# Covariance roots in 14 rounds, one linear layer for two in the last stage, and another order at the start of two attentions

## The chip, the cores and the metric

The kernel runs on one core of a Trainium2 chip. The metric is device microseconds of an execution of the whole program. The engines are TensorE (PE; its weight loads are PEld), VectorE (DVE), ScalarE (ACT), GpSimd (POOL) and SyncE (SP), which issues the DMAs. Each works through its own instructions in order and waits on semaphores.

## What is computed

The input x has 16 images of 128 channels and 32 x 32 pixels. Four layers follow each other:

```
a: qkv = qkv_w x + qkv_b; 8 heads of 16; x += proj(softmax(q k / sqrt(128)) v)
w: covariances of x and of a style tensor in 8 groups of 16 channels;
   x = style^(1/2) content^(-1/2) (x - mean) + style mean
c: group norm, spatial gate; 8 heads of 16 ("S") and 2 heads of 64 ("D");
   silu(ff_w1 [standard, multi] + b1) ff_w2^T + b2, then out_w, out_b,
   group norm, + residual
d: q, k of 16, v of 128 on the result; gamma * softmax(q k) v + x
```

The reference takes the roots of the covariances by eigenvectors.

## The kernel before, in words

The program is a row of stages, each with its own blocks of instructions for every engine: a setup (the constants land in mats_sb and vecs_sb, lines 1861 and 1862), attention a (`attend`), the statistics of style and x, `whiten`, `gate`, attention c (`attend` again, with D heads), and `closing`, which holds the feed-forward's end, the normalisation and attention d.

**An attention** goes over 16 images. Where everything starts, VectorE first writes constants (line 584: four large writes into the key stacks; then vs, negm, wide), then small ones (593 to 607), then takes "reach" (line 628 and 632): in a the maximum of |x|, in c a bound known beforehand. TensorE sums it up (443), GpSimd takes a root (380 to 384), and VectorE makes scale factors (639 to 645) and GpSimd the shift. With these ScalarE evicts q and k (546), GpSimd splits them into two halves of 16 bits (370, 372), SP stores them (286) and loads them again into the stacks (299, twelve DMAs), which waits for the four constant writes (`const_ready`). TensorE waits for all constants at its very first instruction.

For each image and group of heads there are "pair" blocks: TensorE multiplies 128 queries by 1024 keys (468; D heads 476) and VectorE takes the maximum (670). 32 of them make an S group, 16 a D group. Then "lowest" (678) negates the maxima, "turn" transposes them (482), splits them (687, 689), and SP loads them into rows of the stacks (307, four DMAs). Only then come the score blocks with queries and keys turned around (492; 498 and 502 for D), ScalarE's exp (568), and the product with the values (517).

The order of work on every engine comes from `timetable`: each step gets a time in slots, one image of c is 48 slots (16 a group), and the sorted list is what each engine follows. For image 0 of c the pairs of the first group end 5.35 slots ahead of its scores. The next image's q and k products have the times -20.62 and -17.56. Score banks are a ring of three (`st`), maxima have two double banks (`mr`).

**The roots** (`whiten`) are coupled Newton-Schulz rounds for both covariances at once, 24 of them in a loop on TensorE and VectorE: z y of both (964), VectorE forms t = 0.75 - 0.25 z y (939), TensorE forms y t and t z with each product taken twice and added, transposed and not (970, 971), and VectorE copies all four (942).

**The last stage** (`closing`) has its own list, `closing_steps`, with 8 slots an image; the first linear layer is placed 32 slots ahead of an image's scores. Its steps: load (1417, 1418), silu (tanh on ScalarE 1583, u and the product s on VectorE 1661, 1666), w2 (1514, evicted to f2 at 1588), w3 (1517, evicted to fin at 1593), statistics (1001, 1002), group (1520, 1014 to 1020), factors (1026 to 1031), hb (1599), z (1682), its maximum (1688), q and k (1526, evicted to qkf at 1607), split (1477, 1479), stack loads (1429), pairs (1538, maxima 1720), lowest (1725), turn (1543), scores (1550), exp (1617), values (1563), sums of exp on GpSimd (1488, 1491). w2, w3, q k and scores share the ring of three banks. Between the two linear layers there is no nonlinear function.

## Time and profile before

| what | us |
|---|---|
| median of 3 runs | 4781.82 (4778.2 to 4788.98) |
| profiled execution | 4782.51, span 4780.5 |
| PE busy | 4213.2 (88%) |
| DVE busy | 3652.2 (76%) |
| ACT busy | 3126.6 (65%) |
| POOL busy | 1552.7 (32%) |

By the order of time stage a ends near 1505, the statistics near 1597, the roots at 1705, the gate at 1920, stage c at 4132. A busy PE isn't PE at its peak, since matmuls are pipelined and their ends are modelled. In the rows, a matmul of 32-bit operands is two instructions ("x2"). An idle time in brackets stands ahead of the instruction, with what ended it.

### The profile page before, as it was taken

What the parts mean: (1) busy time and instruction counts of PE and PEld (TensorE: products, weight loads), DVE (VectorE), ACT (ScalarE), POOL (GpSimd) and SP (SyncE); (2) the same over time, 40 slices, a digit from 0 to 9 for tenths busy, and PEclk for the clock granted to TensorE, in tenths of its full rate; (3) what the DMA queues carried; (4) which work ended last, traced back from release to release, by engine and by line L of the source; (5) the groups of instructions that cost most, each with busy time, mean ns of one, the idle gap of its engine ahead of it and who ended that gap; (6) DMA issues with size and microseconds to landing.
All of it is one profiled execution on the core that took longest, in us unless ns stands there. A gap on an engine that the chain in (4) does not pass through costs nothing. (4 is left out here: it accounts for less than half of the span.)

```text
span 4780.5 us, 69363 instructions
## 1 busy us (share of the span) xinstructions
PE 4213.2 (88%) x25808; PEld 1243.2 (26%) x25808; DVE 3652.2 (76%) x4203; ACT 3126.6 (65%) x5565; POOL 1552.7 (32%) x862
## 2 busy tenths in 40 slices
PE   3999999999995777499999999999999999588888
PEld 1222222222222633122222222222222222123332
DVE  6999999999992357677777777777777777278874
ACT  1888888888885235177777777777777777234443
POOL 1111011011110023133334444444433343446666
PEclk7999999999998987599999999999999999789999
DMA  2222323223222134112112212121111110112211
GB/s 53 57 55 58 69 46 74 56 46 72 55 44 65 44 115 163 53 35 48 46 43 46 48 37 48 43 48 35 40 48 48 46 33 18 47 60 71 68 55 56
DMA packets 144278, 261.91 MB, mean 55 GB/s; under 512 B 58192, under 2 KB 58192, under 8 KB 143824
## 3 DMA queue, kind: packets, MB, share of 16 engines
q1 hardware_dynamic: 143952, 257.61, 21.3%
q8 instruction: 199, 3.26, 0.3%
q14 instruction: 127, 1.04, 0.1%
HBM read 155.13 MB, written 85.13 MB: 50 GB/s over the span
## 5 line engine op out<-in xcount | busy, mean ns | idle before, releaser
L670 DVE TENSOR_REDUCE c_mx<-banks 128x2 f32<-128x1024 f32 x1280 | 1525.3, 1220 | 352.2 <-PE banks L468 190.1
L568 ACT ACTIVATE c_e<-banks 128x512 f32<-128x512 f32 x2560 | 1388.0, 595 | 585.7 <-PE banks L502 323.0
L670 DVE TENSOR_REDUCE a_mx<-banks 128x2 f32<-128x1024 f32 x1024 | 1208.6, 1218 | 75.7 <-PE banks L468 65.9
L568 ACT ACTIVATE a_e<-banks 128x512 f32<-128x512 f32 x2048 | 1110.9, 595 | 178.9 <-PE banks L492 156.8
L517 PE MATMUL banks<-a_e,a_vs 128*32 128x512 f32 x4096 | 546.4, 605 | 0.2 <-ACT a_e L568 0.2
L517 PE MATMUL banks<-c_e,c_vs 128*32 128x512 f32 x4096 | 545.8, 605 | 0.0
L415 POOL TENSOR_TENSOR c_esum<-c_e,c_esum 128x1024 f32<-128x1024 f32 x224 | 527.1, 2353 | 36.6 <-ACT c_e L568 11.2
L468 PE MATMUL banks<-a_stack 48*128 48x512 f16 x2048 | 390.6, 390 | 74.1 <-DVE a_mx L670 22.9
L492 PE MATMUL banks<-a_stack 50*128 50x512 f16 x2048 | 399.6, 387 | 49.2 <-ACT a_e L568 35.3
L492 PE MATMUL banks<-c_stack 50*128 50x512 f16 x2048 | 398.5, 386 | 42.1 <-ACT c_e L568 35.8
L468 PE MATMUL banks<-c_stack 48*128 48x512 f16 x2048 | 382.2, 392 | 39.8 <-DVE c_mx L670 19.8
L412 POOL TENSOR_TENSOR c_esum<-c_e,made 128x1024 f32<-128x1024 f32 x32 | 60.5, 1892 | 677.1 <-ACT c_e L568 677.1
L1563 PE MATMUL banks<-d_e,d_vd 128*128 128x512 f32 x512 | 267.7, 648 | 11.0 <-issue 10.1
L517 PE MATMUL banks<-c_e,c_vd 128*64 128x512 f32 x1024 | 275.9, 617 | 0.1
L380 POOL TENSOR_TENSOR a_parted<-a_reach,a_over 128x1 f32<-128x1 f32 x16 | 3.0, 190 | 838.9 <-DVE a_reach L652 838.9
L492 PEld LDWEIGHTS banks<-c_stack 50*128 50x128 f16 x2048 | 98.5, 93 | 583.0 <-ACT c_e L568 555.6
L492 PEld LDWEIGHTS banks<-a_stack 50*128 50x128 f16 x2048 | 99.3, 93 | 569.4 <-ACT a_e L568 546.3
L498 PE MATMUL banks<-c_dparts 64*128 64x512 f16 x1536 | 208.3, 376 | 2.0 <-ACT c_e L568 2.0
L468 PEld LDWEIGHTS banks<-c_stack 48*128 48x128 f16 x2048 | 97.0, 94 | 429.9 <-DVE c_mx L670 269.2
L1617 ACT ACTIVATE d_e<-banks 128x512 f32<-128x512 f32 x256 | 137.9, 592 | 105.7 <-PE banks L1550 105.2
L476 PE MATMUL banks<-c_dparts 64*128 64x512 f16 x1536 | 203.0, 376 | 0.0
L1720 DVE TENSOR_REDUCE d_mx<-banks 128x2 f32<-128x1024 f32 x128 | 155.9, 1219 | 39.5 <-PE banks L1538 39.5
(320 smaller groups left out, 4640.7 us busy)
## 6 DMA issues: line engine op xcount, KB each, us to landing
a_stack<-q_halves SPq DMA_DIRECT2D x96, 128.0 KB, 4.3
a_stack<-k_halves SPq DMA_DIRECT2D x96, 128.0 KB, 7.2
c_stack<-q_halves SPq DMA_DIRECT2D x96, 128.0 KB, 4.3
c_stack<-k_halves SPq DMA_DIRECT2D x96, 128.0 KB, 7.0
a_res<-in_x SPq DMA_DIRECT2D x16, 512.0 KB, 4.1
a_xin<-in_x SPq DMA_DIRECT2D x16, 512.0 KB, 8.7
q_halves<-a_parts SPq DMA_DIRECT2D x16, 512.0 KB, 2.9
k_halves<-a_parts SPq DMA_DIRECT2D x16, 512.0 KB, 3.8
```

Source lines behind the costliest of these rows:

```text
L412: nc.gpsimd.tensor_tensor(dst, src, nought, ALU.add).then_inc(esum_done, 1)
L415: nc.gpsimd.tensor_tensor(dst, src, dst, ALU.add).then_inc(esum_done, 1)
L468: mm = nc.tensor.matmul(slot[:, h, :], stack[0][p][rows, two, queries], stack[1][p][rows, two, keys], start=True, stop=True)
L476: mm = nc.tensor.matmul(slot[:, h, :], dparts[0][p][rows, a, queries], dparts[1][p][rows, c, keys], start=(t == 0), stop=(t == 2))
L492: nc.tensor.matmul(bank_of(n - 1 + h), stack[1][p][rows, two, keys], stack[0][p][rows, two, queries], start=True, stop=True).then_inc(st_f ...
L498: nc.tensor.matmul(bank_of(n - 1 + h), dparts[1][p][rows, c, keys], dparts[0][p][rows, a, queries], start=(t == 0), stop=False)
L517: mm = nc.tensor.matmul(po[width * h:width * h + width, :], v, src[:, h, :], start=(kc == 0), stop=(kc == KC - 1), skip_group_check=True, ...
L568: nc.scalar.activation(e[q % 4][:, 2 * i + h, :], bank_of(n - 1 + h), ACT.Exp).then_inc(st_free, 1)
L670: nc.vector.tensor_reduce(mx[j % 2][:, :, i, qc, half], slot[:, :, :], AX.X, ALU.max).then_inc(mr_free, 1)
L1563: mm = nc.tensor.matmul(po, vd[p][:, kc, :], e[block_of(b, half, kp) % 8][:, c, :], start=(kc == 0), stop=(kc == KC - 1), skip_group_check ...
L1617: nc.scalar.activation(e[q % 8][:, c, :], bank_of(n - 1 + c), ACT.Exp).then_inc(st_free, 1)
L1720: nc.vector.tensor_reduce(mx[p][:, qc, :], slot[:, :, :], AX.X, ALU.max).then_inc(mr_free, 1)
```

## The change

In `whiten` the rounds get factors of their own from a recurrence (`root_factors`) and are unrolled; the two covariances have banks and semaphores of their own, and ScalarE copies where VectorE did. In the setup the product of w2 and out_w and the bias carried through it are made once (w23, b23); `closing` has one step w23 in the place of w2 and w3, with load and silu three slots later. In both attentions VectorE makes the small constants, reach and scale factors first and writes the buffer constants right behind them; TensorE waits for constants at its first pair. Image 0 of a is loaded in the setup. In c the first image's S groups take their maxima in two halves of the queries, each with its own lowest, turn and DMAs (eight for four), and scores wait for their half's maxima; that image's pairs get new times.

```diff
-ROOT_STEPS = 24
+LEAST_ROOT, TOP_SHARE, CLOSE = 1e-4, 0.65, 1e-6
...
-               dsum=11.93, proj=(25.58, 31.69))}
+               dsum=11.93, proj=(25.58, 31.69), first=((-11.0, -3.0), (-3.0, 5.0), (5.0, 12.5), (12.5, 19.5), (19.5, 25.5)))}
+
+
+def in_halves(mixed, b, g):
+    return mixed and b == 0 and g < 2
...
+            if in_halves(mixed, b, g):
+                for half in range(2):
+                    chunks, (begin, end) = (KC // 2 * half, KC // 2 * half + KC // 2), place["first"][2 * g + half]
+                    for i in range(16):
+                        add(begin + (end - begin) * i / 16, "pair", b, g, i // 2 % 2, chunks[0] + i // 4, i % 2)
+                    add(end + place["lowest"], "lowest", b, g, *chunks)
+                    add(end + place["turn"], "turn", b, g, *chunks)
+            else:
+                for i in range(16 * group.twos):
+                    if mixed and b == 0:
+                        begin, end = place["first"][4]
+                        when = begin + (end - begin) * i / 16
...
+                if mixed and b == 0:
+                    until = place["first"][4][1]
+                add(until + place["lowest"], "lowest", b, g, 0, KC)
+                add(until + place["turn"], "turn", b, g, 0, KC)
...
-        xin = sb("xin", [P, N])
+        xin, x_loaded = (sb("xin", [P, N]), sem("x_loaded")) if early is None else early
...
-                if kind == "load":
+                if kind == "load" and not (b == 0 and early):
...
+                        at_once, size = (twos, twos * KC) if end - begin == KC else (1, end - begin)
                         for h in range(2):
-                            for row, part in ((64 * h + 48, top), (64 * h + 49, low)):
-                                sp.dma_start(stack[0][p][row:row + 1, first:first + twos, :],
-                                             part[2 * KC * h:2 * KC * h + 2 * KC, :]).then_inc(smax_ready, 16)
+                            for i in range(0, twos, at_once):
+                                src = slice((twos // at_once * h + i) * size, (twos // at_once * h + i + 1) * size)
+                                for row, part in ((64 * h + 48, top), (64 * h + 49, low)):
+                                    sp.dma_start(stack[0][p][row:row + 1, first + i:first + i + at_once, P * begin:P * end],
...
-            pe.wait_ge(const_ready, 7 + 2 * mixed)
+            first_pair = next(step for step in steps if step[0] == "pair")
             for step in steps:
                 kind, b = step[:2]
                 p = b % 2
+                if step == first_pair:
+                    pe.wait_ge(const_ready, 7 + 3 * mixed)
                 if step in mr_n:
...
-                    if (half, kc, i) == (0, 0, 0):
-                        pe.wait_ge(smax_ready, smax_n(b, g))
+                    if (kc, i) == (0, 0):
+                        pe.wait_ge(smax_ready, smax_n[maxima_of(b, g, half)])
...
+            def constants():
+                for p in range(2):
+                    for h in range(2):
+                        nc.vector.memset(stack[1][p][64 * h + 32:64 * h + 64, :, :], STEP).then_inc(const_ready, 1)
...
+                if mixed:
+                    for h in range(2):
+                        mm = nc.vector.memset(sel[64 * h:64 * h + 2, :], STEP)
+                    mm.then_inc(const_ready, 1)
...
                     nc.vector.scalar_tensor_tensor(out=factor[b % 2][:, 1, 0:n_s], in0=over[:, 1:1 + n_s], scalar=REACH, in1=turned[:, 0:n_s],
                                                    op0=ALU.mult, op1=ALU.min).then_inc(factored, 1)
+                    if b == 0:
+                        constants()
...
+def root_factors():
+
+    low, high, out = LEAST_ROOT, 1.0, []
+    while high - low > CLOSE:
+        top = max(((high * high + high * low + low * low) / 3.0) ** 0.5, TOP_SHARE * high)
+        raw = [s * (3.0 * top * top - s * s) for s in (low, high, top)]
+        b = 2.0 / (raw[2] + min(raw[:2]))
+        out.append((3.0 * top * top * b, b))
+        low, high = b * min(raw[:2]), b * raw[2]
+    return out
+
...
+    factors, gain, take = root_factors(), 1.0, []
+    for first, third in factors:
+        take.append(-gain * gain * third / first)
+        gain *= first / 2.0
+    last = len(factors) - 1
...
+        p_trace, p_end = [shared["bank_pairs"][2][:, i, :] for i in range(2)]
+        p_t, p_yz = [[shared["bank_pairs"][n][:, i, 0:2 * P] for i in range(2)] for n in range(2)]
...
-            with dve.Fori(0, ROOT_STEPS) as k:
-                dve.wait_ge(zy_made, k + 1)
+            for k in range(last + 1):
                 for s in range(2):
-                    nc.vector.scalar_tensor_tensor(out=t[:, s, :], in0=p_t[:, P * s:P * s + P], scalar=-0.25, in1=three[:, :],
-                                                   op0=ALU.mult, op1=ALU.add).then_inc(t_ready, 1)
-                dve.wait_ge(yz_made, k + 1)
-                nc.vector.tensor_copy(yz[:, :, :, :].rearrange("p s y c -> p (s y c)"), p_yz[:, :]).then_inc(yz_ready, 1)
+                    dve.wait_ge(zy_made[s], k + 1)
+                    nc.vector.scalar_tensor_tensor(out=t[:, s, :], in0=p_t[s][:, 0:P], scalar=take[k], in1=M["ident"],
+                                                   op0=ALU.mult, op1=ALU.add).then_inc(t_ready[s], 1)
             dve.wait_ge(product, 1)
             dve.wait_ge(root_ready, 1)
-            nc.vector.tensor_scalar(move, p_end[:, 0:P], root[:, :], None, ALU.mult).then_inc(moved, 1)
+            nc.vector.tensor_scalar(move, p_end[:, 0:P], root[:, :], gain * gain, ALU.mult, ALU.mult).then_inc(moved, 1)
...
+        @block.scalar
+        def _(act):
+            for k in range(last + 1):
+                for s in range(2):
+                    act.wait_ge(yz_made[s], k + 1)
+                    nc.scalar.activation(yz[:, s, :, :].rearrange("p y c -> p (y c)"), p_yz[s], ACT.Copy).then_inc(yz_ready[s], 1)
...
-            pe.wait_ge(first_ready, 1)
-            with pe.Fori(0, ROOT_STEPS) as k:
-
-                pe.wait_ge(yz_ready, k + 1)
+            for k in range(last + 1):
                 for s in range(2):
-                    mm = nc.tensor.matmul(p_t[:, P * s:P * s + P], yz[:, s, 1, :], yz[:, s, 0, :], start=True, stop=True)
-                mm.then_inc(zy_made, 1)
-                pe.wait_ge(t_ready, k * 2 + 2)
+                    pe.wait_ge(yz_ready[s], k + 1)
+                    nc.tensor.matmul(p_t[s][:, 0:P], yz[:, s, 1, :], yz[:, s, 0, :], start=True, stop=True).then_inc(zy_made[s], 1)
                 for s in range(2):
+                    pe.wait_ge(t_ready[s], k + 1)
                     for part in range(2):
-                        dst, m = p_yz[:, P * (2 * s + part):P * (2 * s + part) + P], yz[:, s, part, :]
+                        dst, m = p_yz[s][:, P * part:P * part + P], yz[:, s, part, :]
                         nc.tensor.matmul(dst, m, t[:, s, :], start=True, stop=False)
                         mm = nc.tensor.matmul(dst, t[:, s, :], m, start=False, stop=True)
-                mm.then_inc(yz_made, 1)
-            pe.wait_ge(yz_ready, ROOT_STEPS + 1)
+                    mm.then_inc(yz_made[s], 1)
+            for s in range(2):
+                pe.wait_ge(yz_ready[s], last + 2)
...
-        add(start - 37, "load", b)
-        add(start - 34, "silu", b)
+        add(start - 34, "load", b)
+        add(start - 31, "silu", b)
         for half in range(2):
-            add(start - 32 + half + PIECE, "w2", b, half)
-            add(start - 29 + half + PIECE, "w3", b, half)
...
+                if kind == "w23":
                     pe.wait_ge(s_ready, b + 1)
-                    nc.tensor.matmul(bank_of(n), M["c_w2"], half_of(s[p], step[2]), start=True, stop=True).then_inc(st_full, 1)
-                if kind == "w3":
-                    pe.wait_ge(st_free, st_n["w2", b, step[2]])
-                    nc.tensor.matmul(bank_of(n), M["c_out"], half_of(f2[p], step[2]), start=True, stop=True).then_inc(st_full, 1)
+                    nc.tensor.matmul(bank_of(n), w23, half_of(s[p], step[2]), start=True, stop=True).then_inc(st_full, 1)
...
-                    if b > 1:
-                        act.wait_ge(st_full, st_n["w3", b - 2, 1])
-                    act.wait_ge(st_full, st_n[step])
-                    nc.scalar.activation(half_of(f2[p], step[2]), bank_of(st_n[step]), ACT.Identity, bias=V["c_ff_b2"]).then_inc(st_free, 1)
-                if kind == "w3":
+                if kind == "w23":
                     if b > 1:
                         act.wait_ge(z_ready, b - 1)
                     act.wait_ge(st_full, st_n[step])
-                    nc.scalar.activation(half_of(fin[p], step[2]), bank_of(st_n[step]), ACT.Identity, bias=V["c_out_b"]).then_inc(st_free, 1)
+                    nc.scalar.activation(half_of(fin[p], step[2]), bank_of(st_n[step]), ACT.Identity, bias=b23).then_inc(st_free, 1)
...
                 sp.dma_start(vt[:, :], vecs).then_inc(constants_loaded, 16)
+                sp.dma_start(early[0][:, :], x[0]).then_inc(early[1], 16)
...
+                nc.tensor.matmul(folded, M["c_w2"], M["c_out"], start=True, stop=True).then_inc(product_made, 1)
+                nc.tensor.matmul(carried, M["c_out"], V["c_ff_b2"], start=True, stop=True).then_inc(product_made, 1)
...
+                dve.wait_ge(product_made, 2)
+                nc.vector.tensor_copy(w23, folded).then_inc(setup_made, 1)
+                dve.wait_ge(product_made, 3)
+                nc.vector.tensor_tensor(b23, carried, V["c_out_b"], ALU.add).then_inc(setup_made, 1)
```

## Rows read from the trace of the kernel before

**Rows 1.** Busy time by stretches: us; PE, PEld, DVE, ACT, POOL busy; PEclk, DMA, GB/s

```profile
161.00:258.00 97.00, 91.54 (x618) 21.19 (x614) 92.17 (x98) 83.62 (x155) 11.66 (x10) 1.00 0.27 56
...
2353.00:2480.00 127.00, 124.52 (x825) 33.49 (x823) 100.31 (x99) 92.05 (x170) 57.36 (x26) 1.00 0.18 39
...
4378.00:4410.00 32.00, 27.77 (x91) 9.68 (x92) 28.00 (x32) 15.39 (x25) 20.59 (x12) 0.95 0.21 72
```

**Rows 2.** Order of time, start of stage a: start, us, engine, line, operation

```profile
9.54 3.47 DVE L584 MEMSET a_stack<- 32x4096 f16 x1 [1.41 <-PEq L1858]
...
22.68 3.47 DVE L584 MEMSET a_stack<- 32x4096 f16 x1 [0.91 <-issue]
...
30.72 1.18 DVE L628 TENSOR_REDUCE a_xm<-a_xin 128x1 f32<-128x1024 f32 x1
...
34.92 0.16 DVE L645 SCALAR_TENSOR_TENSOR a_factor<-a_over,a_turned 128x1 f32<-128x1 f32 x1
...
43.84 2.12 POOL L372 TENSOR_TENSOR a_parts<-a_qkf,a_parts 128x1024 f16<-128x1024 f32 x1
...
48.84 2.67 SPq L299 DMA_DIRECT2D a_stack<-q_halves  x6
...
62.18 1.03 PE L468 MATMUL banks<-a_stack 48*128 48x512 f16 x4 [21.49 <-DMA a_stack<-k_halves]
```

**Rows 3.** Order of time: rounds of the roots, their end, a ScalarE operation of the gate

```profile
1608.69 0.71 PE L964 MATMUL banks<-w_yz 128*128 128x128 f32 x4 [0.78 <-DVE w_yz L942]
...
1609.98 0.49 PE L970 MATMUL banks<-w_t,w_yz 128*128 128x128 f32 x2 [0.58 <-DVE w_t L939]
...
1612.07 0.69 DVE L942 COPY w_yz<-banks 128x512 f32<-128x512 f32 x1 [2.15 <-PE banks L971]
...
1703.65 0.49 PE L975 MATMUL banks<-w_yz 128*128 128x128 f32 x2 [0.78 <-DVE w_yz L942]
...
1704.18 0.35 DVE L945 TENSOR_SCALAR move<-banks,w_root 128x128 f32<-128x128 f32 x1 [0.58 <-PE banks L975]
...
1732.22 0.47 ACT L1201 ACTIVATE g_th<-banks,made 128x256 f32<-128x256 f32 x1 [0.18 <-PE banks L1159]
```

**Rows 4.** Order of time, start of stage c to its first D block

```profile
1921.17 3.47 DVE L584 MEMSET c_stack<- 32x4096 f16 x1 [5.23 <-PEq L1896]
...
1960.61 2.68 SPq L299 DMA_DIRECT2D c_stack<-q_halves  x6
...
1966.61 0.43 SPq L277 DMA_DIRECT2D c_xe<-se  x1
...
1972.78 1.03 PE L468 MATMUL banks<-c_stack 48*128 48x512 f16 x4 [15.22 <-DMA c_stack<-k_halves]
...
2011.91 0.22 DVE L678 TENSOR_REDUCE c_negm<-c_mx 128x32 f32<-128x64 f32 x1
...
2022.44 0.63 PE L492 MATMUL banks<-c_stack 50*128 50x512 f16 x2
...
2115.59 0.82 PE L498 MATMUL banks<-c_dparts 64*128 64x512 f16 x6 [0.47 <-ACT c_e L568]
```

**Rows 5.** Tile view of c_xe: its loads' time from issue to landing

```profile
DMA to landing us min/median/max: 4.4/4.7/8.6
```

**Rows 6.** Order of time, last stage: first image, and one in steady state

```profile
4149.58 0.69 DVE L1001 BATCH_NORM_STATS2 d_g_parts<-d_fin 128x6 f32<-128x512 f32 x1 [6.68 <-ACT d_fin L1593]
...
4364.77 1.12 PE L1514 MATMUL banks<-d_s,mats_sb 128*128 128x512 f32 x2 [1.75 <-ACT d_qkf L1607]
...
4368.18 1.02 PE L1514 MATMUL banks<-d_s,mats_sb 128*128 128x512 f32 x2
...
4370.57 1.96 PE L1563 MATMUL banks<-d_e,d_vd 128*128 128x512 f32 x4 [0.83 <-issue]
```

**Rows 7.** Groups by line, last stage, 4286 to 4690 us: busy, mean, idle before

```profile
L1543 PE MATMUL banks<-mats_sb,d_negm 128*128 128x128 f32 x11 | 3.3, 300 | 16.7 <-DVE d_negm L1725 16.7
```

**Rows 8.** Groups by line, whole run: the silu product

```profile
L1666 DVE SCALAR_TENSOR_TENSOR d_s<-d_th,d_u 128x1024 f32<-128x1024 f32 x16 | 41.9, 2621 | 1.0 <-ACT d_th L1583 0.5
```

More of the change, by code:

```diff
@@ L119, in timetable @@
             until = first - place["lead"][g]
[L120 to L127 removed]
+            if in_halves(mixed, b, g):
[10 more added lines that the diff above has]
+                        when = begin + (end - begin) * i / 16
+                    elif mixed:
+                        when = until - (16 * group.twos - i) / place["rate"][g]
+                    else:
+                        when = until - SLOTS + i // 2 + place["maxima"][i % 2]
+                    add(when, "pair", b, g, i // 16, i % 16 // 2, i % 2)
+                if mixed and b == 0:
+                    until = place["first"][4][1]
+                add(until + place["lowest"], "lowest", b, g, 0, KC)
+                add(until + place["turn"], "turn", b, g, 0, KC)
             for half in range(2):
@@ L164, in numbered, with attend @@
     return out
-def attend(nc, tag, groups, shared, W, x_in, xe_in, res_in, out, scratch, scale_s, scale_d, bias, most, final):
+def attend(nc, tag, groups, shared, W, x_in, xe_in, res_in, out, scratch, scale_s, scale_d, bias, most, final, early=None):
     zero, ident, ones = (shared[n] for n in ("zero", "ident", "ones"))
@@ L181, in attend @@
     mr_n = numbered(steps, bound=1, v=1, pair=1, turn=1, dsum=1, proj=1)
+    turns = [step[1:] for step in steps if step[0] == "turn"]
+    turn_n = {step: n + 1 for n, step in enumerate(turns)}
+    smax_n = {}
+    for b, g, begin, end in turns:
+        smax_n[b, g, begin, end] = max(smax_n.values(), default=0) + (64 if end - begin == KC else 64 * groups[g].twos)
+    parts_of = lambda b, g: [step for step in turns if step[:2] == (b, g)]
     pv_n = numbered(steps, pv=1)
@@ L300, in _ @@
                 if kind == "turn":
-                    g = step[2]
+                    g, begin, end = step[2:]
                     sp.wait_ge(mr_free, mr_n[step])
@@ L896, in whiten @@
         power = sb("power", [P, 1])
-        three = sb("three", [P, P])
         ridge = sb("ridge", [P, P])
@@ L1884, in program @@
                 x, None, x, scratch["y0"], scratch, head_scale, 0.0,
-                {"qk": [V["a_qb"], V["a_kb"]], "out": a_out}, None, "bias")
+                {"qk": [V["a_qb"], V["a_kb"]], "out": a_out}, None, "bias", early)
         with ExitStack() as inner:
```

124 lines of the change are left out of this document (55 added, 69 removed).

## The prediction

> **What bounds the kernel now.** I read the busy time by stretches first, because each stage has another limit [rows 1]. In the middle of the first attention (stage a) VectorE works 92.17 of 97 us: it is the bound there, so whatever moves the first pair of score blocks moves the whole stage. In the second attention (stage c) TensorE works 124.52 of 127 us at a granted clock of 1.00, and VectorE has a fifth of the time free: what counts is how early TensorE gets into that state. In the last stage TensorE works 27.77 of 32 us at 0.95 and VectorE 28.00: neither is full, and the two wait for each other. Then I read the order of time where stages begin: in a [rows 2], in the rounds of the covariance roots [rows 3] and in c [rows 4], with the landing time of a load [rows 5], engines wait in a chain, and a microsecond saved in the chain is one saved at the end. Last come one image of the last stage [rows 6] and two groups of instructions there [rows 7, 8].
>
> The sum is made against the profiled execution, 4782.5 us (span 4780.5), which is 0.7 us above the median of the three runs shown, 4781.8.
>
> **Setup and the start of a.** Setup gains two matmuls and two VectorE operations; from a two-instruction matmul (0.49) and the VectorE operation behind it (0.35) [rows 3], partly overlapped, 0.8 us, bounds 0.3 and 1.5, all on the path. The early load of image 0 is issued behind the two constant loads, some 7 us ahead of its former place; a load of its size takes at most 8.6 us [rows 5], so it lands before VectorE asks for it. Now VectorE writes constants from 9.54 and only then takes the maximum over x (30.72); the scale factors end at 34.92 + 0.16 = 35.08 [rows 2]. After the change VectorE starts at 9.54 + 0.8 = 10.3, needs about 1 us for small constants, and the same 35.08 - 30.72 = 4.36 us gives factors at 15.7. The four large writes, 9.54 to 22.68 + 3.47 = 26.15 today, come behind them: 16.6 us, to 32.3. The stack loads wait for these writes; their other condition is GpSimd's split and the stores, 48.84 - 35.08 = 13.8 us behind the factors, at 29.5. So they start at 32.3, and with the 62.18 - 48.84 = 13.3 us that follow today the first pair is at 45.6: **-16.5 us**. Queued behind the waiting stack loads on SP stands image 1's load, as before; the copies of V wait on VectorE behind the constants, until about 37, ahead of the first pair.
>
> No row shows a constant write beside a GpSimd operation. The bounds: no effect; or GpSimd stands still through the writes and its four passes (at most 4 x 2.12 us) come behind them: 15.7 + 16.6 + 8.5 + (48.84 - 43.84 - 2.12) + 13.3 = 57.0, a gain of 5.2. The nearest row is the product d_s, which averages 2621 ns in a stage where GpSimd works [rows 8]; but it reads two tiles, and a constant write reads none, so I take no effect. The Trainium skill (SBUF — State Buffer, "Who interferes with whom") says that a VectorE instruction with at most one input in SBUF, outside the two-port modes, doesn't contend with GpSimd; by that rule this part is -16.5, by full exclusion -5.2, and no run here shows which.
>
> **The roots.** Carrying out the diff's recurrence gives 14 rounds for 24. A round now takes (1703.65 - 1608.69) / 23 = 4.13 us [rows 3]: products 0.71, sixteen matmul instructions 1612.07 - 1609.98 = 2.1, copy 0.69, the rest VectorE's t and gaps. Sixteen in 2.1 us are 0.11 each and 0.3 of drain. After the change the two matrices alternate and ScalarE copies. TensorE's order per round: first product (its copy is ready), wait for the second copy, second product, eight instructions, eight instructions; VectorE's t (at most 0.35) hides under them. The loop that closes is 8 x 0.11 + 8 x 0.11 + drain 0.3 + ScalarE's wait 0.18 and work 0.47 (the 128x256 row of rows 3) + second product 2 x 0.11 + gap 0.05 = 2.98 us. 24 x 4.13 - 14 x 2.98 = 99.1 - 41.7 = **-57.5 us** rounded. Bounds: TensorE's issue alone, 20 x 0.11 = 2.2 a round, gives -68; no overlap of the two matrices, about 5.5 a round, gives -22. The new order overlaps them, so I stay near the first. The first round is slower in both, after a pause of TensorE.
>
> **The start of c.** The factors don't need x here. VectorE starts at 1921.17, has about 1 us of small work, then 4.36 less the maximum over x (1.18) plus 0.3 for two more columns = 3.5: factors at 1925.7, the four writes until 1942.3, stack loads 18.3 us ahead of 1960.61 [rows 4]. x lands by about 1929 at worst, and matmuls, split and stores take some 13 us more: 1942, level with it. Pairs could start at 1954.5. But the new timetable puts two matmuls of image 1 ahead of all pairs; its loads follow the first stack load by 1966.61 - 1960.61 = 6.0, at 1948.3, and with up to 8.6 to land TensorE stands until 1957; two pairs of matmul instructions, 1.0 each [rows 6] and double that after a pause, take 3.8. First pair at 1960.8, 12 us ahead of 1972.78.
>
> Then the halves. Now 32 pairs take 2011.91 - 1972.78 = 39.1, and the first score block comes at 2022.44 [rows 4]. After: 16 pairs, 18.5; from the negated maxima to the first score block 10.5 pass today, with pairs in between; I estimate 6.4 as needed (four DMA issues of 0.6 on SP, 4 for transpose, split and landing), and four more DMAs make it 8.8; first score block at 1988, 34 us earlier. It isn't all kept. By the timetable 42 pairs stand ahead of the scores now and 23 after, so 19 move into the 32 slots that take 2115.59 - 2022.44 = 93.2 us. On TensorE they cost 19 x 0.3 = 6; on VectorE 19 x 1.22 = 23, where a steady image leaves it 27 of 127 us, 20 of 93. With a wait for the second half's maxima I take 102 to 103: **-24 us**. Bounds: halves worth nothing, -12; everything kept, -34. From slot 26 on the timetable is the old one.
>
> **The last stage.** Each image loses two pairs of 512-column matmul instructions and two ScalarE evictions. In a steady image [rows 6] the first pair waits 1.75 us for d_qkf. The next user of that ring of banks, the second score block, stands 1.3 behind d_qkf now (the pair's 1.12 and a maxima pair); after the change it waits for an exp, about 0.5 behind d_qkf: 0.8 goes. The second pair is worth 1.0. Most of the 0.83 ahead of the values' matmul goes too: its exp stood behind the removed eviction. Sum 2.5 an image, over some 11 images in steady state 28. In the opening images one matmul and eviction goes out of the chain: the first image's VectorE stands 6.68 for two of them, 3.2 go; the other four save some 0.5 each. **-33 us.** The silu product moves behind the maximum over z, where VectorE waits for TensorE now; its load moves with it, three slots (over 12 us) ahead of it and behind the four DMAs of the maxima on SP: covered. Without that idle time it would cost 1.2 an image. Late next is the negated maximum, 16.7 us in 11 images [rows 7], 1.5 each, which stays. Bounds: -8 (the stalls close up again) and -52 (the product also leaves the normalisation's chain, 1.4 to 2 an image, since GpSimd stretches it there).
>
> Sum: 4782.5 - 16.5 - 57.5 - 24 - 33 = **4651.5 us**.
>
> **The rivals.** (1) GpSimd stands still behind the constant writes in both attentions: a gives 5.2, c loses the same 11 and gives 13, sum 108.7: 4674. For it: d_s. Against: the writes read nothing.
> (2) The last stage keeps its period, since the chain of normalisation, d_hb, d_qkf and exp sets it: 5 us there: 4679.5. For it: the 1.75 us that TensorE waits for d_qkf. Against: TensorE is busy for seven eighths of the time.
> (3) The halves don't do what they say, because VectorE is full in image 0: c gives 12: 4663.5.
> (4) More than forecast: the roots go at TensorE's issue and the product leaves the chain: 57.5 becomes 68 and 33 becomes 52: 4622.
> (5) Slower: TensorE's lower clock in the last stage. With less work between the same waits the granted clock, 0.95 now, stays at the 1.2 GHz level. TensorE works 27.77 / 32 of an image's 404 / 11 = 36.7 us [rows 1, 7], less 2 for the removed pairs: 29.8; doubled over 11 images this adds 328 us: 4979. It decides once 131 / 328 = 40% of that work runs at the lower level. Against: the waits get shorter, and 0.95 is held through them today. The Trainium skill (TensorE: Matmul & The Clock Gate, "What's actually happening") says that the clock follows how busy the array has been and halves after idling; by that rule alone a stage with less matmul work is the one at risk, 4979 instead of 4651.5; the trace speaks against it by its 0.95.
>
> **How the numbers follow.** Chances: forecast 0.62, (1) 0.10, (2) 0.12, (3) 0.08, (4) 0.06, (5) 0.02. The range 4618 to 4690 holds (1) to (4) and the forecast with its bounds, several losses at once left out. A measurement of this kernel can tell some 0.2% (9.6 us) from no change. All but (5) are faster by far more; I leave 0.01 for no change and 0.03 for slower.
>
> **What would show it.** Right: first pair of a near 45.6; 14 rounds of about 3 us with ScalarE between them; c's first score block 34 us nearer to c's start; steady images of the last stage near 34 us. Wrong: GpSimd's split stretched beside the constant writes; TensorE waiting for image 1's x ahead of c's pairs by more than 4 us; rounds over 4 us; a granted clock under 0.9 in the last stage.

## The result and the profile after

The changed kernel takes 4656.33 us (median of 4 runs, 4654.65 to 4657.91), the kernel before beside it 4785.4 (4 runs): a ratio of 0.973, 95% interval 0.972 to 0.975. The forecast was 4651.5. The profiled execution takes 4655.39 us with a span of 4653.6, 126.9 less than before. Where these 126.9 us went, between marks of the two timelines:

| stretch | before | after | difference | forecast |
|---|---|---|---|---|
| start to the last result of a | 1503.0 | 1485.6 | -17.4 | -16.5 |
| on to the first VectorE instruction of `whiten` | 94.7 | 93.1 | -1.6 | 0 |
| on to the last root product | 105.9 | 45.3 | -60.6 | -57.5 |
| on to c's first VectorE instruction | 217.5 | 215.8 | -1.7 | 0 |
| on to c's first D score block (slot 32) | 194.4 | 179.5 | -14.9 | -24 |
| on to the last result of c | 2012.7 | 2013.2 | +0.5 | 0 |
| on to the first d_y | 157.9 | 156.9 | -1.0 | -5 |
| on to the sixteenth d_y, and the end | 494.3 | 464.1 | -30.2 | -28 |

The busy time by stretches, for [rows 1]: a's and c's middle stand as they were, and one image of the last stage is a window of 34.2 us.

```profile
161.00:258.00 97.00, 91.26 (x616) 21.57 (x612) 91.55 (x102) 83.46 (x154) 12.96 (x15) 1.00 0.25 54
2270.00:2396.00 126.00, 123.67 (x827) 33.56 (x823) 99.36 (x99) 90.41 (x167) 57.38 (x26) 1.00 0.21 46
4257.90:4292.10 34.20, 29.96 (x101) 10.83 (x101) 26.81 (x37) 15.32 (x26) 22.79 (x13) 0.95 0.23 75
```

a's start, in order of time (compare [rows 2]): the last scale factor at 14.64, the constant writes behind it, GpSimd's split beside the writes, the stack loads, the first pair.

```profile
14.64 0.16 DVE L676 SCALAR_TENSOR_TENSOR a_factor<-a_over,a_turned 128x1 f32<-128x1 f32 x1
15.70 3.47 DVE L630 MEMSET a_stack<- 32x4096 f16 x1 [0.91 <-issue]
17.53 1.89 POOL L396 TENSOR_TENSOR a_parts<-a_qkf,made 128x1024 f16<-128x1024 f32 x1 [2.32 <-ACT a_qkf L574]
...
28.84 3.47 DVE L630 MEMSET a_stack<- 32x4096 f16 x1 [0.91 <-issue]
32.34 2.67 SPq L322 DMA_DIRECT2D a_stack<-q_halves  x6
45.23 1.03 PE L496 MATMUL banks<-a_stack 48*128 48x512 f16 x4 [24.85 <-DMA a_stack<-k_halves]
```

One root round, from one second product to the next (compare [rows 3]): 2.75 us, and TensorE stands 0.25 of them.

```profile
1588.25 0.49 PE L1016 MATMUL banks<-w_yz 128*128 128x128 f32 x2 [0.25 <-ACT w_yz L1007]
1588.58 0.39 PE L1021 MATMUL banks<-w_t,w_yz 128*128 128x128 f32 x2
...
1590.36 0.39 PE L1016 MATMUL banks<-w_yz 128*128 128x128 f32 x2
1590.56 0.38 ACT L1007 ACTIVATE w_yz<-banks 128x256 f32<-128x256 f32 x1 [0.51 <-PE banks L1022]
1591.00 0.49 PE L1016 MATMUL banks<-w_yz 128*128 128x128 f32 x2 [0.25 <-ACT w_yz L1007]
```

c's start (compare [rows 4]): TensorE stands 19.11 us until image 1's inputs have landed, and that image's two query-and-key steps, 3.75 us, come ahead of the first pair.

```profile
1839.91 0.28 DVE L615 TENSOR_REDUCE c_largest<-mats_sb 128x1 f32<-128x128 f32 x1
1864.81 2.77 SPq L322 DMA_DIRECT2D c_stack<-k_halves  x6
1868.09 0.43 SPq L300 DMA_DIRECT2D c_xe<-se  x1
1877.14 3.75 PE L476 MATMUL banks<-c_xin,mats_sb 128*128 128x512 f32 x4 [19.11 <-DMA c_xe<-se]
1880.82 0.67 PE L496 MATMUL banks<-c_stack 48*128 48x512 f16 x4
1908.55 0.61 PE L520 MATMUL banks<-c_stack 50*128 50x512 f16 x2 [1.82 <-DMA c_stack<-c_low]
```

c from the first score block to the first D block (us, then busy PE, PEld, DVE, ACT, POOL, and the granted clock): first the whole stretch in the kernel before, then four parts of it in the changed kernel. There VectorE has most time in the first part and is nearly full in the third only (23.89 of 25 us). Over the four parts it is busy for 87.2 of 111 us and TensorE for 95.1; before, it was 67.2 and 89.1 of 94. So VectorE's idle time hardly shrank (26.8 to 23.8), although it got 20.0 us more work.

```profile
2022.00:2116.00 94.00, 89.09 (x574) 22.91 (x576) 67.20 (x66) 75.88 (x139) 12.07 (x6) 0.93 0.18 38
```
```profile
1909.00:1935.00 26.00, 22.09 (x101) 6.33 (x99) 14.80 (x17) 16.56 (x29) 8.05 (x4) 0.82 0.08 31
1935.00:1960.00 25.00, 20.84 (x134) 5.32 (x132) 19.14 (x21) 16.80 (x32) 4.03 (x2) 0.93 0.45 64
1960.00:1985.00 25.00, 21.44 (x160) 5.04 (x156) 23.89 (x26) 17.62 (x34) 0.00 (x0) 1.00 0.02 3
1985.00:2020.00 35.00, 30.74 (x233) 7.91 (x227) 29.34 (x28) 25.30 (x47) 0.00 (x0) 1.00 0.11 39
```

Nine images of the last stage, the kernel before and then after: 37.7 and 34.5 us an image.

```profile
4286.20:4625.70 339.50, 291.88 (x945) 105.49 (x945) 270.94 (x325) 148.71 (x244) 215.23 (x117) 0.93 0.21 67
```
```profile
4189.50:4500.10 310.60, 271.14 (x909) 98.63 (x909) 238.05 (x326) 137.84 (x226) 206.24 (x117) 0.95 0.22 73
```

Of the 3.2 us an image, (291.88 - 271.14) / 9 = 2.3 are TensorE's busy time and 0.9 its waits. Two pairs of 512-column matmul instructions less account for 2 x 1.02 [rows 6]; the remaining 0.3 goes with a granted clock of 0.95 for 0.93. What still waits in an image of the changed kernel (compare [rows 6]; the wait for d_qkf is gone, and an exp that stands behind d_hb on ScalarE took its place):

```profile
4254.07 2.36 POOL L1542 TENSOR_TENSOR d_esum<-d_esum,d_e 128x1024 f32<-128x1024 f32 x1
4254.15 2.30 DVE L1078 TENSOR_TENSOR d_g_a<-d_g_rstd,vecs_sb 128x1 f32<-128x1 f32 x1 [1.41 <-POOL d_g_rstd L1515]
4254.83 1.98 PE L1611 MATMUL banks<-d_e,d_vd 128*128 128x512 f32 x4
4256.93 1.15 ACT L1642 ACTIVATE d_hb<-d_h,d_g_b 128x1024 f32<-128x1024 f32 x1 [3.44 <-DVE d_g_b L1083]
4258.64 1.06 ACT L1660 ACTIVATE d_e<-banks 128x512 f32<-128x512 f32 x2
4259.27 0.39 PE L1598 MATMUL banks<-d_stack 50*128 50x512 f16 x2 [2.14 <-ACT d_e L1660]
4259.59 3.33 PE L1611 MATMUL banks<-d_e,d_vd 128*128 128x512 f32 x4
```

### The profile page after: what moved, and what is told of

It is laid out like the page before. It is cut to its first block and busy times, and to the rows that moved or that the text cites. A ratio compares the mean times of both kernels' runs of the same rounds, so it can differ in the third digit from the quotient of the medians.

```text
span 4653.6 us, 68684 instructions
## 1 busy us (share of the span) xinstructions
PE 4149.5 (89%) x25550; PEld 1213.7 (26%) x25550; DVE 3600.5 (77%) x4166; ACT 3118.8 (67%) x5561; POOL 1545.3 (33%) x862
## 5 line engine op out<-in xcount | busy, mean ns | idle before, releaser
L520 PE MATMUL banks<-c_stack 50*128 50x512 f16 x2048 | 398.6, 386 | 45.6 <-ACT c_e L596 36.0
L496 PEld LDWEIGHTS banks<-a_stack 48*128 48x128 f16 x2048 | 100.1, 94 | 329.3 <-DVE a_mx L703 238.8
```

The lines of the kernel that those rows point to most:

```text
L496: mm = nc.tensor.matmul(slot[:, h, :], stack[0][p][rows, two, queries], stack[1][p][rows, two, keys], start=True, stop=True)
L520: nc.tensor.matmul(bank_of(n - 1 + h), stack[1][p][rows, two, keys], stack[0][p][rows, two, queries], start=True, stop=True).then_inc(st_f ...
```

## The experiments

Each is the changed kernel (4656.3, ratio 0.973) with one edit. A ratio is against the kernel before on the same chip, with its 95% interval.

**The order at both starts**

```diff
+            constants()
             nc.vector.memset(power[:, :], 0.5).then_inc(weighed, 1)
...
-                    if b == 0:
-                        constants()
```

> The changed kernel, with all constants written ahead of the scale factors again in both attentions; the early load of a's first image stays. Theory (the order alone made both heads shorter): a's first pair at 62 instead of 45.2 us, 17 us; in c the first stack load 17 us later and the first pair 11 us later, 50 to 52 after c's first VectorE instruction, all of it kept to the first D block because the halves stay: 4656 + 17 + 11 = 4684. Rival (in c the pairs wait for image 1's x anyway, so the order brings c little): 4656 + 17 + 3 = 4676. Second rival (the early load made a's head shorter, not the order): a's first pair stays under 52, 4665 or less.

Measured: 4693.15, ratio 0.982 (0.980 to 0.983), 36.8 us more. a's first pair is at 64.4 instead of 45.2. c begins at 1858.0, its stack loads go at 1897.3 and its first pair comes 59.4 us behind the start instead of 40.9; the first D block stands at 197.2 instead of 179.5. So the order is worth 19.1 in a and 17.7 in c, the sum of both is the difference of the medians, and c was underestimated: image 1's x is issued behind the stack loads (1902.9), and everything behind them moves with them. From the timeline of c's start in this run:

```profile
1858.04 3.47 DVE L613 MEMSET c_stack<- 32x4096 f16 x1 [5.21 <-PEq L1947]
1897.27 2.68 SPq L322 DMA_DIRECT2D c_stack<-q_halves  x6
1902.87 0.36 SPq L298 DMA_DIRECT2D c_xin<-sh  x1
1917.47 1.04 PE L496 MATMUL banks<-c_stack 48*128 48x512 f16 x4
```

**The early load alone** taken back:

```diff
-                sp.dma_start(early[0][:, :], x[0]).then_inc(early[1], 16)
```

> The changed kernel, with image 0's load of a issued in a again, at 9.5 us, and not behind the constants' loads. Theory (now that the scale factors come first, a waits for x: VectorE asks for it at 10.5): a load of this size lands 4 to 9 us after its issue, at 14 to 18, so all of a's head comes 3 to 8 us later, first pair at 48.5 to 53, kept to the end: 4660 to 4664. Rival (the four constant writes set the stack loads, and x has time): first pair within 1 us of 45.2, 4656.

Measured: 4659.63, ratio 0.974 (0.972 to 0.976); first pair of a at 50.1, 4.9 us later than in the changed kernel (45.2 to 46.8 in the runs that leave a's start as it is), since VectorE stands 4.65 us for x. As the theory had it by the mark; the medians, 3.3 us apart with overlapping intervals, can't show it. Of the order's gain in a, this much hangs on the load. The maximum over x in this run's timeline:

```profile
14.83 1.22 DVE L659 TENSOR_REDUCE a_xm<-a_xin 128x1 f32<-128x1024 f32 x1 [4.65 <-DMA a_xin<-in_x]
```

**c's first image without halves**, on the timetable of before:

```diff
-    return mixed and b == 0 and g < 2
+    return False
...
-                    if mixed and b == 0:
-                        begin, end = place["first"][4]
-                        when = begin + (end - begin) * i / 16
-                    elif mixed:
+                    if mixed:
...
-                if mixed and b == 0:
-                    until = place["first"][4][1]
```

> The changed kernel, with the maxima of c's first image in one piece again, on the timetable of before; the constants stay behind the scale factors. In the changed kernel c's first score block comes 68.6 us after c's first VectorE instruction and its first D score block 179.5 us after it; in the kernel before these were 101.3 and 194.4. Theory (the halves bring the first score block forward by over 20 us and the 32 slots behind it give most of that back): without halves the head of before comes back, less the 10.7 us by which the first pair is earlier, so the first D block is at 184 and the whole at 4661, 4 us more. Rival (the halves keep what I forecast for them, about 12 us): the first D block at 191, the whole at 4668. Second rival (the halves bring nothing or cost): 179.5 or less, 4656 or less.

Measured: 4654.29, ratio 0.973 (0.972 to 0.975). The profiled execution is 13 us above that median, 9.6 of it in a, which the edit doesn't touch, so c's marks are taken from c's start: first pair 36.4, first score block 86.1 (68.6 with halves), first D block 178.5 (179.5 with halves). The halves bring the first score block 17 us forward and nothing is left of it: the second rival. So c's gain is the order's: 194.4 to 178.5 without the halves. Here are VectorE's maxima between first pair and first D block, before, after and in this run (count, busy us, mean ns, idle), and the whole stretch in the same three:

```profile
L670 DVE TENSOR_REDUCE c_mx<-banks 128x2 f32<-128x1024 f32 x93 | 109.1, 1218 | 38.9 <-PE banks L468 29.1 <-PE banks L476 9.6
```
```profile
L703 DVE TENSOR_REDUCE c_mx<-banks 128x2 f32<-128x1024 f32 x93 | 108.6, 1218 | 33.4 <-PE banks L496 30.1 <-PE banks L504 3.2
```
```profile
L698 DVE TENSOR_REDUCE c_mx<-banks 128x2 f32<-128x1024 f32 x93 | 109.1, 1220 | 31.0 <-PE banks L491 21.2 <-PE banks L499 9.6
```
```profile
1972.80:2115.60 142.80, 117.27 (x659) 27.93 (x659) 113.12 (x109) 77.04 (x141) 16.08 (x8) 0.78 0.14 34
```
```profile
1880.80:2019.40 138.60, 108.32 (x658) 26.94 (x659) 113.33 (x115) 76.66 (x140) 16.09 (x8) 0.86 0.13 30
```
```profile
1886.10:2028.20 142.10, 115.92 (x659) 27.92 (x661) 113.17 (x109) 76.96 (x141) 16.09 (x8) 0.80 0.14 34
```

All 93 maxima lie in that stretch in every order, and VectorE has 113 us of work in it; the stretch lasts 142.8 before, 138.6 after and 142.1 here. Neither engine fills it: VectorE is idle for 25 to 30 us of it, and so is TensorE. Nearly all of VectorE's idle time ahead of its maxima is ended by TensorE's pairs (in the changed kernel 30.1 and 3.2 of 33.4 us, the wait for the first pair included). That the stretch keeps its length is shown; what keeps it is not.

**The pairs set closer**, to use VectorE's idle time at the start:

```diff
-first=((-11.0, -3.0), (-3.0, 5.0), (5.0, 12.5), (12.5, 19.5), (19.5, 25.5))
+first=((-11.0, -3.0), (-3.0, 2.5), (2.5, 8.0), (8.0, 14.0), (14.0, 20.5))
```

> The changed kernel, with the pairs of c's first image set closer in the timetable: the second group's and the D group's maxima end up to 5.5 slots earlier. In the changed kernel the 32 slots from the first score block to the first D block take 110.9 us (93.2 before); VectorE is busy for 14.8 of the first 26 us there, 19.1 of the next 25, 23.9 of the next 25 and 29.3 of the last 35. Theory (the halves were given back because the pairs are spread over slots in which VectorE is full later and idle early): the idle time at the start is used, the first D block comes 4 to 7 us earlier, at 173 to 176 after c's first VectorE instruction, 4650 to 4653. Rival (the work between first pair and first D block is what counts, wherever the pairs stand): 178 to 181, 4655 to 4658. Second rival (pairs put ahead of score blocks hold ScalarE and TensorE up): later than 181, over 4658.

Measured: 4656.9, ratio 0.974 (0.972 to 0.976); first D block at 182.1, the stretch from the first pair 139.3 us with 113.1 of VectorE. The time is the first rival's; the mark, later than 181, is the second's, and the theory is out. The early slots get slower (18.5 us for the first four, 15.6 in the changed kernel) by what the late ones gain.

**Image 1's steps behind the first pairs**

```diff
-            add(ahead + place["qk"][i], "qk", b, i // 2, i % 2)
+            add(ahead + (-2.9 + i if mixed and b == 1 and i < 2 else place["qk"][i]), "qk", b, i // 2, i % 2)
```

> The changed kernel, with the two query-and-key matmuls of c's image 1 that stand ahead of all score pairs moved behind the first half's pairs. TensorE stands 19.1 us there, until x of image 1 has landed, and starts the pairs 3.7 us later, 40.9 us after c's first VectorE instruction. Theory (that wait holds the pairs up): the stack loads, the last of them issued at 1867.6 and landing some 7 us later, are all that is left, so the first pair comes 5 to 6 us earlier, at 35, and the first score block about 5 earlier; what is left of it at the first D block is between 0 and 5, so 4651 to 4656. Rival (the stack loads land no earlier, because image 1's x shares the queues with them): first pair within 1 us of 40.9 less 3.7, and no more than 2 us in the whole.

Measured: 4654.87, ratio 0.974 (0.972 to 0.975). First pair at 36.3, first score block at 65.2, first D block at 176.0, 3.5 us earlier than in the changed kernel; in the runs that leave c as it is this mark lies between 177.8 and 180.3, so some 2 to 4 us are kept. TensorE now stands for the stack loads themselves (timeline, first pair):

```profile
1877.80 1.04 PE L496 MATMUL banks<-c_stack 48*128 48x512 f16 x4 [18.22 <-DMA c_stack<-k_halves]
```

The theory is borne out in c's marks; the medians, 1.5 us apart, can't show it.

**Two writes of four ahead of the first loads**

```diff
-                        if b == 0:
-                            sp.wait_ge(const_ready, 4)
+                        if b < 2:
+                            sp.wait_ge(const_ready, 2 * b + 2)
```

> The changed kernel, in which the stack loads of the first image wait for two of the four large constant writes (those into their own buffer) and the loads of the second image for all four. Theory (a's stack loads, issued at 32.3, waited for the writes, while the stores of q and k had landed at 29.5): a's first pair 2.8 us earlier, at 42.4, all of it kept because VectorE is the bound of a; in c the loads come 1.5 us earlier: 4652 to 4654. Rival (the loads share the queues with what runs beside them and land no earlier): under 1 us, 4656.

Measured: 4648.59, ratio 0.972 (0.970 to 0.974): a's first pair at 41.8, 3.5 us earlier (the theory had 2.8), shown by the mark. c's first D block is 1.9 earlier (1.5), which the spread of that mark (177.8 to 180.3 in the runs that leave c as it is) doesn't show. The medians are 7.7 us apart, more than these marks give, and the intervals of the two ratios overlap. a's start in the timeline: the loads go ahead of the fourth write.

```profile
28.42 2.67 SPq L322 DMA_DIRECT2D a_stack<-q_halves  x6
28.71 3.47 DVE L630 MEMSET a_stack<- 32x4096 f16 x1 [0.91 <-issue]
...
41.76 1.04 PE L496 MATMUL banks<-a_stack 48*128 48x512 f16 x4 [20.94 <-DMA a_stack<-k_halves]
```

**The root copies on VectorE**, the alternation kept:

```diff
-                    nc.scalar.activation(yz[:, s, :, :].rearrange("p y c -> p (y c)"), p_yz[s], ACT.Copy).then_inc(yz_ready[s], 1)
...
+                    nc.vector.tensor_copy(yz[:, s, :, :].rearrange("p y c -> p (y c)"), p_yz[s]).then_inc(yz_ready[s], 1)
```

> The changed kernel, with the copies of the root rounds on VectorE again instead of ScalarE; the two matrices still alternate. A round takes 2.75 us (4.13 before). Theory (the alternation shortened the round, and whoever copies 128x256 does it in 0.4 us while TensorE works on the other matrix): 2.7 to 2.9 a round, 4656 to 4658. Rival (ScalarE is needed, since VectorE makes t and copies in one order and each waits for the other): 3.2 to 3.6 a round, 4663 to 4668.

Measured: 4657.51, ratio 0.974 (0.972 to 0.975); a round takes 2.79 us for 2.75. So it isn't ScalarE that shortened the round, but what else the change did to it: the two matrices alternate, with banks and semaphores of their own, and the loop is unrolled. No run takes these apart; the order of instructions speaks for the alternation. Second products of two rounds in the timeline:

```profile
1602.01 0.49 PE L1012 MATMUL banks<-w_yz 128*128 128x128 f32 x2 [0.29 <-DVE w_yz L992]
...
1604.80 0.49 PE L1012 MATMUL banks<-w_yz 128*128 128x128 f32 x2 [0.29 <-DVE w_yz L992]
```

**The last stage: the merged layer issued twice, and the product at its old place**

```diff
+                    nc.tensor.matmul(bank_of(n), w23, half_of(s[p], step[2]), start=True, stop=True)
                     nc.tensor.matmul(bank_of(n), w23, half_of(s[p], step[2]), start=True, stop=True).then_inc(st_full, 1)
```

> The changed kernel, with each matmul of the merged layer issued twice into the same bank, the first one overwritten: TensorE gets back the two 512-column steps an image that the change removed, some 2 us, but none of the evictions and no bank. Theory (TensorE's work is what the merged layer saves): the period grows by about 2 us, 34.2 to 36.2, and the whole by 24 to 28, near 4682. Rival (TensorE has the time, since it waits for an exp and for the negated maximum in every image; the saving was the eviction and the bank): under 0.7 us an image, 4656 to 4665.

Measured: 4679.89, ratio 0.979 (0.977 to 0.980), 23.6 us more. Seven images take 253.9 us, 36.3 each: 1.7 more of busy TensorE, while its waits stay at (253.90 - 223.05) / 7 = 4.4 an image, as they are in the changed kernel ((310.60 - 271.14) / 9 = 4.4). Another 8.6 us came ahead of the first d_y. TensorE's work counts nearly in full though it waits. The other 1.4 us between this run's image and the 37.7 of before belong to what it doesn't bring back (two evictions, a bank, the product's place). The seven images by busy time:

```profile
4196.80:4450.70 253.90, 223.05 (x735) 82.68 (x735) 177.31 (x253) 106.92 (x176) 161.64 (x91) 0.95 0.21 70
```

```diff
-        add(start - 34, "load", b)
-        add(start - 31, "silu", b)
+        add(start - 37, "load", b)
+        add(start - 34, "silu", b)
```

> The changed kernel, with the silu product and its load back at their places of before in the last stage (slots -34 and -37), the two layers still one. Theory (both parts of the change count in a steady image: one pair of matmul steps less on TensorE, and the product, 1.23 us instead of 3.25, no longer beside GpSimd's work): the period, 36.5 before and 34.2 after, is near 35.5, and the whole near 4670. Rival (the merged layer alone brought it): 34.2, 4656. Second rival (the product's move alone brought it): 36.5 or more, 4683.

Measured: 4658.75, ratio 0.974 (0.973 to 0.976): the rival. The product is slow again, 3254 ns for 1226, but TensorE never waits for it, and nine images take 34.9 us each (34.5 in the changed kernel, 37.7 before): the merged layer alone made the images shorter. From c's last result to the first d_y this run takes 155.8 us, 1.1 less than the changed kernel; in the other runs that leave the last stage as it is that stretch varies from 156.3 to 157.2. The product in the groups by line:

```profile
L1709 DVE SCALAR_TENSOR_TENSOR d_s<-d_th,d_u 128x1024 f32<-128x1024 f32 x8 | 26.0, 3254 | 0.3
```

**The exp that TensorE waits for, out from behind d_hb.** First the whole step was moved, on all engines:

```diff
-        add(start - 24.9, "factors", b)
+        add(start - 23.93, "factors", b)
```

> The changed kernel, with one step of the last stage moved in ScalarE's order: the gated shift d_hb, which waits for VectorE's d_g_b, stands behind the second half of d_qkf and the next exp instead of ahead of them. In a steady image of 34.2 us TensorE waits 2.1 us for that exp, and the values' matmuls behind the wait take 3.33 us for 1.98 at a lower granted clock. Theory (ScalarE's order makes the wait: the exp was ready and stood behind an instruction that waited 3.4 us for VectorE): both go, about 3.5 us an image over 12 images, 4614, period near 30.8. Rival (the chain of the normalisation sets the period, d_hb comes 1 us later through the moved exp, and d_z with it): the period stays within 0.7 of 34.2, 4648 to 4664. Second rival (half of it: the wait goes but the next one, 1.6 us for the negated maximum, grows): 32.5, 4635.

Measured: 4709.2, ratio 0.985 (0.983 to 0.987), 53 us more: none of the theories. GpSimd took the split of d_qkf ahead of d_g_rstd, and the wait, now 4.27 us, was back one exp later (timeline):

```profile
4280.38 2.12 POOL L1530 TENSOR_TENSOR d_parts<-d_qkf,d_parts 64x1024 f16<-64x1024 f32 x1
4282.47 0.54 POOL L1515 TENSOR_TENSOR d_g_rstd<-d_g_var,d_minus_half 128x1 f32<-128x1 f32 x1
4283.04 0.16 DVE L1078 TENSOR_TENSOR d_g_a<-d_g_rstd,vecs_sb 128x1 f32<-128x1 f32 x1 [4.54 <-POOL d_g_rstd L1515]
...
4286.40 0.61 PE L1598 MATMUL banks<-d_stack 50*128 50x512 f16 x2 [4.27 <-ACT d_e L1660]
```

Then ScalarE's instruction alone:

```diff
+        add(start - 23.93, "hb", b)
...
-                if kind == "factors":
+                if kind == "hb":
                     act.wait_ge(gn_step, GN_STEPS * (b + 1))
```

> The changed kernel, with ScalarE's d_hb alone moved behind the second half of d_qkf and the next exp; GpSimd's d_g_rstd and VectorE's d_g_a and d_g_b stay at their places (the run before moved all of them with d_hb, and GpSimd then took the split of d_qkf first). Theory (the exp that TensorE waits for stood behind d_hb): the 2.1 us wait and the slower values' matmuls behind it (3.33 for 1.98) go, about 3.5 us an image in 12 images: period 30.8, 4614. Rival (the chain through d_hb and d_z sets the period, so what the exp gains d_z loses): within 0.7 of 34.2, 4648 to 4664. Second rival (the wait comes back at the next exp, which now stands behind d_hb): 33 to 36, either side of 4656.

Measured: 4662.92, ratio 0.975 (0.973 to 0.977), 6.6 us more, 35.4 an image over nine images. TensorE's wait for the exp falls from 16.3 to 7.1 us in these nine images, but its wait ahead of the sum over z's maximum, until VectorE has done a pair's maxima, grows from 3.1 to 15.8. In the image shown it is 1.69, with the slow matmuls behind it (timeline):

```profile
4296.01 2.71 DVE L1726 SCALAR_TENSOR_TENSOR d_z<-d_fin,d_g_a,d_hb 128x1024 f32<-128x1024 f32 x1
4304.35 0.38 PE L1572 MATMUL banks<-d_wr,mats_sb 128*128 128x2 f32 x2 [1.69 <-DVE d_mx L1764]
4305.48 3.22 PE L1612 MATMUL banks<-d_e,d_vd 128*128 128x512 f32 x4
```

My theory fell in both. The two runs fit a loop that goes through the normalisation and through the engines' own orders: a wait taken out at one place comes back at another, while work put back (the run with the layer issued twice) counts. That there is such a loop is argued from these runs and not shown.

**Together:** the two writes, image 1's steps, and the product at its old place for the first three images (the diffs above, the last one with `b < 3`).

> The changed kernel with three edits together: the stack loads of the first image wait for their own two constant writes (a run before: a's first pair at 41.8 instead of 45.2 us, c's first D block 1.9 us earlier), the two query-and-key matmuls of c's image 1 stand behind the first half's pairs (a run before: first D block 3.5 us earlier), and the silu products of the last stage's first three images stand at their places of before, where they are out of the chain (a run before: the first result 1.1 us earlier). If the three add up: 4656.3 - 3.5 - 5.4 - 1.1 = 4646, first D block of c at 174. Rival (the two edits in c take away the same wait): the first D block at 176, 4648. Second rival (nothing is kept beyond the first pairs): 4652 or more.

Measured: 4647.01 (5 runs, 4645.89 to 4654.05), ratio 0.972 (0.971 to 0.974); a's first pair at 41.8, c's first at 34.8 behind its start, the first D block at 172.2, better than the 174 expected. The first d_y came no earlier (157.4 behind c's last result, 156.9 in the changed kernel). It is the lowest median of this study, 9.3 us under the changed kernel, and the intervals of the two ratios overlap.

## Why the prediction was right, and where it was not

**a** was right: -17.4 for -16.5. The factors are done at 14.8 (forecast 15.7), the stack loads go at 32.3 as forecast, and the first pair is at 45.2 (45.6). The factors come earlier because VectorE begins in a at 9.56 and not at the 10.3 of the sum; in exchange 0.91 us stand between the factors and the first large write, which the sum didn't have, and that leaves the rest where it had it. Rival 1 is out: GpSimd's passes beside the writes took 1.89 and 2.12 us, no more than anywhere. The Trainium skill (SBUF — State Buffer, "Who interferes with whom") says that a VectorE instruction with at most one input in SBUF, outside the two-port modes, doesn't contend with GpSimd; the trace agrees for the constant writes. The early load is in time, as forecast: VectorE takes the maximum over x without a wait, and the run without the load loses 3 to 5 us. The 17.4 are of one execution each, and a varies: the run without halves ended it 9.6 us later with its first pair at 45.6.

**The roots** were right: 14 rounds. The term that was a size off is the round, 2.98 in the sum and 2.75 measured: the copy took 0.38 and not 0.47, and the gap ahead of the second product is 0.25 of TensorE's time. 24 x 4.13 - 14 x 2.75 = 60.6 is the difference measured. The run with the copies on VectorE shows that ScalarE, which the sum gave the copies to, was worth 0.04 a round.

**The start of c** was right up to the first score block (first pair 10.7 us earlier for 12, first score block 32.6 for 34) and wrong behind it. The step that failed: "On VectorE they cost 19 x 1.22 = 23, where a steady image leaves it 27 of 127 us, 20 of 93 ... I take 102 to 103" for the 32 slots. They took 110.9. I had set the moved pairs against the free time that VectorE has on average in a steady image. VectorE got 20.0 us more work there, not far from my 23, but its idle time was not used up: 26.8 us before, 23.8 after, so the stretch grew by nearly all of that work. From the first pair to the first D block the time is 135 to 143 us in every run. Why VectorE's idle time can't be filled stays open. Rival 3 (the halves do nothing, chance 0.08) is what happened, shown by the run without them; its reason, that VectorE is full, is not what the rows show. The order, for which I took 12, made up for part of it: it is worth 15.9 without the halves and 17.7 with the new timetable in place. My sign of being wrong, image 1's x holding the pairs up by more than 4 us, came too: 4.6 by the run that moves its steps, 2 to 4 of them kept to the first D block.

**The last stage** was right in the sum (-31 for -33) and shifted inside. A steady image gave 3.2 for my 2.5, and not in the terms of the sum: I had one pair's busy time, 1.0, and 1.5 of waits; measured are 2.3 of busy time and 0.9 of waits. The opening gave 1.0 for my 5. There the moved product stands in VectorE's order between the operand of z's bound and the scale factors: u and s take 2.0 and 3.8 us in images 1 and 2, and TensorE has the bound done sooner. What this costs isn't shown: the run with the product back gains 1.1, hardly outside the spread of that stretch, and the run with three edits together, which has it back for three images, gains nothing. What became of the 4 us is open. My sentence that the product's move costs nothing in a steady image held, and so did "late next is the negated maximum": 14.9 us in nine images before, 14.8 after. Rival 2 (the period keeps) is out: 37.7 became 34.5.

**Not in the sum:** 1.6 us between a and the roots and 1.7 in the gate, both less. No run touches them, and they stay open. The misses, +9.1 in c and +4 at the last stage's opening against -3.1, -2.2, -0.9 and these -3.3, nearly cancel: that the total came within 5 us is in part luck.

**The clock** (rival 5) didn't fall: 0.95 over nine images of the last stage, 0.93 before. Before, every third image had 0.87 and a longer wait; now the first six have 0.95 each and the other three 0.90, 0.91 and 1.00.

## What to carry to other kernels

When work is brought forward, look at the whole stretch from the new start to the point where the old order is met again, and don't count an engine's average idle time there as free: here an earlier first score block moved nothing at the first D block. Where an engine's order has several waits, taking one out can bring another one back, as both runs that moved d_hb did; taking work out shortened the images here. Buffer constants belong behind whatever the first dependent chain needs, and the loads should wait for their own constants, not for all.

## What was not expected of the hardware

A VectorE product of 128x1 took 2.30 us (d_g_a at 4254.15) while GpSimd ran a 128x1024 sum of 2.36 us that began 0.08 us earlier; the same instruction took 0.16 us with GpSimd idle (4283.04 in the run with the whole step moved). A constant write of 3.47 us beside GpSimd's passes delayed neither. After TensorE had stood 2.14 us for the exp, its next four 512-column instructions took 3.33 us for 1.98, at a granted clock of 0.57, so the level of 1.2 GHz for a part of them; after the 1.64 us for the negated maximum in the same image they took 1.98, at a granted clock of 1.00, the level of 2.4 GHz.
